# Attention and FFN on eight cores: bias matmuls budgeted at more columns, a unit's first values a block later, pauses ahead of two FFN waits, a larger late budget

## The diff under test

Four edits to the order and the pace of the work; no operation is added or taken away. A bias matmul is entered in the budget as 900 columns instead of 400. The first values matmuls of every unit but the first are issued one block later, together with the second ones. Two pauses stand ahead of the waits for the normalised rows and for the mixed rows in `ffn`. From unit 21 on (`HALF`) the budget of a block is 1,500 columns instead of 1,300.

```diff
@@ prep
                         else:
                             tp = PE.sig(f)
-                        yield (400, 0)
+                        yield (900, 0)
@@ slot
             if 0 <= n < NS:
                 weights(n)
-            if n >= LAG:
-                values(n - LAG)
-                if (n - LAG) % KS == KS - 1:
-                    take_sums(n // KS - 1)
-                    epis.append(epilogue(n // KS - 1))
+
+            v = n - LAG
+            if v >= KS and v % KS == 1 and v < NS:
+                values(v - 1)
+            if v >= 0 and (v < KS or v % KS):
+                values(v)
+                if v % KS == KS - 1:
+                    take_sums(v // KS)
+                    epis.append(epilogue(v // KS))
             if 0 <= n < NS:
                 product(n)
             if s < NT + 6:
                 behind(3700, 1.5)
                 turn_step(s)
             else:
-                behind(1700 if n < 5 * KS else 1300, 0.62)
+                behind(1700 if n < 5 * KS else 1300 if n < HALF else 1500, 0.62)
@@ ffn
             yield from norm_tiles(1e-5, y, toks)
 
+            yield PAUSE
+            yield PAUSE
             PE.wait(toks[3])
```

## The program it belongs to

```python
# x: (2, 8192, 1024) f32; 16 heads of 64
h = layernorm(x, eps=1e-6) * ln_gamma + ln_beta
q, k, v = (split_heads(h @ W.T + b) for W, b in ((Wq, bq), (Wk, bk), (Wv, bv)))
s = einsum('bhqd,bhkd->bhqk', q, k) / 8
s = sigmoid(s - mu) * exp(s)
s = s / sum(s, axis=-1)
x = layernorm(x + merge_heads(s @ v) @ Wo.T + bo)
# FFN with a shift by one token
x_prev = concat([0, x[:, :-1]])
xr = mu_r * x + (1 - mu_r) * x_prev;  xk = mu_k * x + (1 - mu_k) * x_prev
out = sigmoid(xr @ W_r.T) * (square(relu(xk @ W_k.T)) @ W_v.T)
return layernorm(x + out)
```

## Baseline

| what | value |
|---|---|
| time before, median of 3 runs | 4326.29 us (4320.69 to 4334.42) |
| the profiled execution: its own time | 4326.51 us |
| its span on the slowest core (all cores) | 4324.2 us (4308.1 to 4324.2) |
| PE busy | 3453.6 us, 80% |
| VectorE busy | 3343.0 us, 77% |
| ScalarE busy | 3930.3 us, 91% |
| ScalarE busy from 4180 us to the end | 4.78 us of 144 |
| granted TensorE clock, mean of the core | 0.862 |

### One profiled run, no edit

The page is one execution under the profiler, slowest core; times in us unless marked ns, Lnnn a source line. Parts: engine busy times, 40 slices in busy tenths (PEclk is TensorE's granted clock), DMA queues, the critical chain, the costliest instruction groups (busy, mean ns, idle before and its releaser), DMA issues.

```text
span 4324.2 us, 58782 instructions; the slowest of 8 cores (4308.1 to 4324.2 us)
## 1 busy us (share of the span) xinstructions
PE 3453.6 (80%) x15282; PEld 1406.0 (33%) x15282; DVE 3343.0 (77%) x4049; ACT 3930.3 (91%) x4275; POOL 216.0 (5%) x360
## 2 busy tenths in 40 slices
PE   4556988888888888888788888987787877787774
PEld 2333434443334333333333332222222222222222
DVE  5555788878887788878877767778877887789876
ACT  3667999999999999999999999999999999999960
POOL 0000011100100001000000000100000000000000
PEclk8776899989998999979977877578888789888997
DMA  6443334333332333323444442611111211121110
GB/s 205 164 155 125 116 119 125 112 104 107 116 112 78 111 98 117 114 77 124 141 128 138 141 133 81 125 58 49 47 45 49 78 44 47 40 86 44 44 56 20
DMA packets 251967, 419.13 MB, mean 97 GB/s; under 512 B 30466, under 2 KB 213762, under 8 KB 241412
## 3 DMA queue, kind: packets, MB, share of 16 engines
q1 hardware_dynamic: 226564, 335.68, 25.8%
q0 software_dynamic: 25088, 79.71, 6.0%
HBM read 352.36 MB, written 71.30 MB: 98 GB/s over the span
## 4 chain that ended last, share of the span: by engine, by line
ACT 54%; PE 19%; issue 16%; DVE 10%; ACTq 1%; DVEq 0%; DMA 0%; SPq 0%; POOL 0%
ACT tb L105 46%; PE sc L96 8%; PE op L96 6%; ACT eb L105 6%; DVE wb L123 5%; PE bg L96 5%; ACT xn L105 1%; ACTq L55 1%; PE bg L101 1%; ACT xnt L105 1%; DVE dn L721 0%; DVEq L55 0%; DVE stat L488 0%; DVE kev L114 0%; ACT th L105 0%
## 5 line engine op out<-in xcount | busy, mean ns | idle before, releaser
L123 DVE SCALAR_TENSOR_TENSOR wb<-tb,eb 128x1024 bf16<-128x1024 bf16 x2048 | 2494.4, 1223 | 828.5 <-ACT eb L105 699.2
L105 ACT ACTIVATE tb<-sc 128x1024 bf16<-128x1024 f32 x2048 | 2868.2, 1408 | 82.7 <-PE sc L96 73.3
L105 ACT ACTIVATE eb<-sc 128x1024 bf16<-128x1024 f32 x2048 | 2882.8, 1414 | 0.0
L96 PE MATMUL sc<-qt,kb 67*128 67x512 bf16 x4096 | 1409.0, 429 | 609.7 <-ACT eb L105 605.1
L96 PE MATMUL op<-wb,vb 128*128 128x512 bf16 x4096 | 1427.2, 434 | 24.5 <-DVE s1b L109 21.7
L96 PEld LDWEIGHTS sc<-qt,kb 67*128 67x128 bf16 x4096 | 294.2, 101 | 1395.6 <-issue 1377.8
L96 PEld LDWEIGHTS op<-wb,vb 128*128 128x128 bf16 x4096 | 440.0, 108 | 664.6 <-issue 301.3
L96 PE MATMUL bg<-b_wv,xnt 128*128 128x256 bf16 (+1 forms) x2560 | 315.2, 262 | 67.4 <-DVE kev L114 67.4
L96 PE MATMUL bg<-xnt,b_wk 128*128 128x512 bf16 x1024 | 307.6, 407 | 6.8 <-ACT xnt L105 2.8
L96 PEld LDWEIGHTS bg<-b_wv,xnt 128*128 128x128 bf16 x2560 | 229.1, 103 | 191.7 <-issue 83.5
L105 ACT ACTIVATE xnt<-bg 128x1024 bf16<-128x1024 bf16 x64 | 66.1, 1032 | 100.9 <-PE bg L101 100.9
(11 more groups left out here) (157 smaller groups left out, 1619.2 us busy)
## 6 DMA issues: line engine op xcount, KB each, us to landing
vb<-vd SPq DMA_DIRECT2D x512, 192.0 KB, 2.5
kb<-ktd SPq DMA_DIRECT2D x512, 128.0 KB, 2.9
xnt<-xnd SPq DMA_DIRECT2D x64, 1024.0 KB, 5.6
vd<-vev POOLq DMA_DIRECT2D x128, 192.0 KB, 4.0
vxb<-vd SPq DMA_DIRECT2D x128, 192.0 KB, 2.4
xb<-xkv SPq DMA_DIRECT2D x32, 512.0 KB, 4.0
att<-xkv SPq DMA_DIRECT2D x32, 512.0 KB, 4.3
xnd<-xnt POOLq DMA_DIRECT2D x16, 1024.0 KB, 4.6
```

Source lines behind the costliest of these rows:

```text
L96: return lambda e: e.matmul(out, lhsT, rhs, start=start, stop=stop)
L105: return lambda e: e.activation(out, in_, func, **kw)
L123: return lambda e: e.scalar_tensor_tensor(out, a, s, b, op0=op0, op1=op1)
```

## Timing with the edit

Faster: a run takes 0.84% less time than it did.

Over 13 runs each, the kernel went from a median of 4334.42 us to 4298.56 us (4287.29 to 4316.43): ratio 0.9916, 95% interval 0.9898 to 0.9933, that is 36 us less.

A forecast was written before the change was run, and what follows sets the result against it. ScalarE was taken to set the pace from about 420 to 4170 us, so gains come from its idle time or the tail: 20 + 9 - 3 + 10 = 36 us, so 4290 us, range 4274 to 4309.

The forecast's parts named there:

- The tail: After the last exp: 24 third-pass FFN matmuls, final norm and a 6.46 us VectorE wait; 10 us expected back.
- The cost of 3 us: Between 2850 and 4170 us: three FFN matmuls in nearly every block instead of two or three, costing about 3 us.
- The strongest objection: At low TensorE clock, a third FFN matmul delays ScalarE 0.1 us in half the last 704 blocks: 35 us, 4325 us.
- The pauses and the later first values: Between 2850 and 4170 us, where ScalarE waits 30.3 us: these two edits should return about 9 us.
- The longest wait: ScalarE's 3.4 us wait between 2850 and 4170 us, placed before one block at the start of a transpose phase.
- The spread bias matmuls: Between 440 and 1940 us: one or two bias matmuls a block instead of three or four return about 20 of 30.4 us.

## Afterwards

### Why the prediction was right, and where its terms were not

The forecast was 36 us less and 36 us were measured, and its direction and range hold. (It stood at 4290 us because it started from three runs of the kernel before, at 4326.29 us; thirteen runs put that kernel at 4334.42 and the new one at 4298.56.) But the terms are shared out otherwise: two errors cancelled, and that the sum came out to the microsecond is luck.

**The main cause is the larger late budget**, and it works through a threshold. With it alone the kernel took 4302.91 us, ratio 0.9931, about 30 of the 36 us (20 to 40 by its interval). One output group of an FFN pass is eight matmuls of 512 columns, 4,096 in all. At 1,300 columns a block three blocks pay off 2,600 after the first two, and 1,496 stand against the third: more than one budget, so the loop stops, and what closes the group, its last matmul or its VectorE steps, goes out in a fourth block. From 4,096 / 3 = 1,365 columns on it goes out in the third. A pass has 32 such groups, and 32 blocks of 1.83 us are 59 us; the second pass fell by 63 us, from 455 to 392, and from 238 blocks to 207. With 1,375 columns alone, which give the same program as 1,500, the ratio was 0.9934; 1,360 would still have given the kernel before.

**The tail** was put at 10 us, on the reckoning that some 40 blocks are saved over three passes, less 10 for the pauses, and that the third pass ends near the last exp but not before it. It gave 16.5 us (146.8 to 130.3). The step that failed is the proportion of columns to blocks: with the larger budget alone 31 blocks were saved in the second pass, not 13, and with all four edits the third pass was stored 71 us before the last exp. The mechanism was right: VectorE no longer stands 6.46 us for the late input, nor does the third pass's end run ahead of the last one's sums.

**The cost of 3 us**, put down for a third FFN matmul in nearly every block, was wrong in sign: with the larger budget alone the last 11 units fell by 9 us (1338.0 to 1329.2). The blocks hold hardly more matmuls than before: over the second pass those with three went from 73 to 80 and those with one or two from 48 to 32, while those with none went from 117 to 95. The shorter time lies in ScalarE's waits, which in these units fell from 31.0 to 23.6 us (means of the eight cores). They fell while the first two passes run, from 24.3 to 16.5 us, and not behind them (6.6 and 7.0 us), so that the stretch at the end without FFN work has no part in it. The granted clock rose in the first two passes (medians of the cores, 0.838 to 0.871 and 0.852 to 0.864) and fell behind them (0.882 to 0.809). Whether the clock or the smaller number of blocks took the waits away was not tried. The strongest objection, 35 us lost because a third matmul makes ScalarE wait whenever TensorE's clock is low, did not come true: with the larger budget alone ScalarE's wait for scores between 2850 and 4150 us was 21.9 us, and 30.3 before on the same core.

**The pauses and the later first values** were given 9 us together. The longest wait that they were to end, 3.4 us, was put at the start of the transposes; it stood at their end, where TensorE waits for the mixed rows, and one of the two pairs of pauses lies there too. The pauses alone took 11 us off the last 11 units, gave 6 of them back in the tail, and made a ratio of 0.9981. Next to the larger budget the tail's loss falls away, since the third pass has 71 us to spare: the two together made 0.9914, with a tail of 129.6 us. The later first values alone gave 1.0016 (0.9999 to 1.0033), if anything a loss: they took TensorE's wait for the copies from 21.7 to 0.6 us, but ScalarE waited as long for its scores as before, 72.9 us against 71.7, so that TensorE had made these waits up by then. What they add is a block with four values matmuls, behind which ScalarE can wait anew; from the timeline of the kernel with all four edits, just behind the end of a unit:

```profile
1518.64 1.91 PE L96 MATMUL op<-wb,vb 128*128 128x512 bf16 x4
...
1522.84 1.02 ACT L105 ACTIVATE tb<-sc 128x1024 bf16<-128x1024 f32 x1 [1.48 <-PE sc L96]
```

**The spread bias matmuls** were to return 20 of 30.4 us of ScalarE's waits. Alone they made 1.0008 (0.9993 to 1.0023). The step that failed is that fewer of them in a block leave ScalarE hardly any wait: a bias matmul multiplies one column and still takes 0.43 us of a block, where several such blocks follow each other and the granted clock is 0.50, the lower of TensorE's two levels, 1.2 GHz. Before, in the stretch 884.5 to 894 us (busy time and instructions of PE, PEld, DVE, ACT, POOL; granted clock, DMA share, GB/s):

```profile
884.50:894.00 9.50, 9.50 (x37) 6.84 (x37) 4.87 (x5) 5.63 (x7) 0.00 (x0) 0.50 0.50 160
```

And with the bias budget alone changed, 877 to 895 us:

```profile
877.00:895.00 18.00, 18.00 (x58) 10.05 (x57) 10.29 (x12) 14.96 (x17) 0.00 (x0) 0.50 0.15 39
```

A block with two of them takes 2.37 us, one with four 3.23 us, against ScalarE's 1.83. Sixteen bias matmuls make eight blocks of the one, which lose 8 x 0.54 = 4.3 us, or four of the other, 4 x 1.40 = 5.6 us, before TensorE's head start is taken off. Around the bias matmuls ScalarE's waits, mean of the cores, fell from 23.9 to 15.9 us. All its waits between 435 and 2835 us went only from 39.4 to 36.6 us, where kernels with the same program as before in this stretch show up to 43.8, and the time of these units did not move.

A likely reason for the price, not tried by itself, is in the weight loads of the kernel before, 884 to 894 us, all at the low level: each bias matmul has two loads of f32 weights (112 are listed for the 56 of the keys), of 334 ns each, and a values matmul one load of bf16 weights, of 151 ns.

```profile
L96 PEld LDWEIGHTS bg<-bet_c,st_wq 128*128 128x128 f32 x27 | 6.6, 334 | 1.4 <-issue 1.1
...
L96 PEld LDWEIGHTS op<-wb,vb 128*128 128x128 bf16 x6 | 0.9, 151 | 1.7 <-issue 1.7
```

The Trainium skill, "TensorE: Matmul & The Clock Gate", section "Weight-path perf modes — Fast Weight Load (FWL) and DoubleRow", says that its fast weight load is used for 128 weights that are not FP32; the two rows agree in direction, at a factor of 2.2.

So 20 us foreseen for the bias matmuls did not come, and the larger budget gave about as much more than foreseen: 30 us alone, where 10 - 3 had been put down for it. Nothing in the forecast tied the one error to the other.

### What to carry to other kernels

Where background work is let in by a budget per block and what is over is carried on, ask which multiple the pieces come in: a budget just under a whole fraction of a group costs a block for every group, and a few per cent more columns can be worth all that a large raise is. Work that must be done before the tail is best measured by when it ends against the last instruction of the pacing engine; once it ends earlier, pauses that delay it need not cost anything, as here. An idle time of an engine that does not set the pace, 21.7 us here, may be removed without any gain.

### What the hardware showed that was not expected

With the FFN work done early, TensorE runs at the low level, and is listed as busy throughout. The stretch 4090 to 4157 us of the kernel before, where the third pass still runs, and of the kernel with all four edits:

```profile
4090.00:4157.00 67.00, 51.47 (x201) 18.04 (x201) 47.21 (x44) 66.17 (x76) 0.00 (x0) 0.95 0.13 38
...
4090.00:4157.00 67.00, 67.00 (x148) 15.97 (x147) 47.55 (x42) 67.00 (x74) 0.00 (x0) 0.50 0.16 49
```

ScalarE is not held up by it: it is busy for 67.00 of 67 us. But the tail begins at that level: its first seven projection matmuls took 3.19 us, the seven of the next group 2.00 and of the third 1.67, so that a little of what the early end gains is given back. And a matmul with a single f32 column cost nearly as much of a block, 0.43 us, as one of 512 bf16 columns at the same clock (seven took 3.19 us, 0.46 us each).
